# Second cross-attention: where the squared norms of the queries are made

### What does this kernel compute?

```python
def rmsnorm(x, w, eps=1e-5):
    var = jnp.mean(x * x, axis=-1, keepdims=True)
    return w * (x * jax.lax.rsqrt(var + eps))
# x: (4, 256, 512), context: (4, 64, 512); 32 query heads, 8 key/value heads, head size 128
q = (layernorm(x) @ q_proj_w.T)       # per head: (4, 256, 128)
k = (context @ k_proj_w.T)            # per head: (4, 64, 128), shared by 4 query heads
v = (context @ v_proj_w.T)
q, k = rmsnorm(q, q_norm_w), rmsnorm(k, k_norm_w)
attn = softmax(q @ k.T / sqrt(128) + mask)
x = x + tanh(g) * (attn @ v) @ o_proj_w.T
```

### What does the change do?

The queries' high part, twice that high part, and the keys now lie in one tensor (`kq`), so that one product can stream 128 columns of keys and 128 columns of queries. Each score product becomes 256 columns wide: against the keys it gives the scores, against the queries' own block it gives q q^T, whose diagonal holds the squared norms; the low part's product is with twice the high part. The transposes of the squares go away, and ScalarE's square becomes a doubling copy. VectorE multiplies the q q^T blocks (128x512 for a part) with the identity and sums them. Scores and blocks of a unit take three PSUM banks, of which the two parts share the middle one. The product of the scores with the norm moves from VectorE to GpSimd, `logit` gets two buffers, the evictions of the scores are done by part, and the order of the work within a unit is changed on all four engines.

```diff
+        kq = sb(r1, "kq", [P, K1 + 2 * Q1], F32R)
+        k1 = kq[:, 0:K1].rearrange("p (g b r n) -> p g b r n", g=2, b=BATCH, r=2)
+        q1T_hi = kq[:, K1:K1 + Q1].rearrange("p (h n) -> p h n", h=GH1)
+        q1T_2hi = kq[:, K1 + Q1:K1 + 2 * Q1].rearrange("p (h n) -> p h n", h=GH1)
-        q_sq = sb(r1, "q_sq", [P, GH1, SEQ])
-        logit = sb(r1, "logit", [P, TB * GH1, CTX])
+        logit = sb(r1, "logit", [P, 2, TB * GH1, CTX])
...
-        bank_ss = ctx.enter_context(nc.psum_tensor("bank_s", [P, 2, 512], F32))
+        bank_ss = ctx.enter_context(nc.psum_tensor("bank_s", [P, 3, 512], F32))
-        bank_o = bank("bank_o")
+        bank_o = bank_ss[:, 2, :]
...
+        def kq_moving(i, h, c, twice):
+
+            k_at = (i // BATCH % 2 * BATCH + i % BATCH) * 2 * CTX
+            q_at = K1 + twice * Q1 + h * SEQ + c * P
+            base = kq[:, k_at:k_at + P]
+            return bass.AP(base.tensor, base.offset, [base.ap[0], [q_at - k_at, 2], [1, P]])
+
+        def s1_block(i, h, c):
+
+            at = place1(h, i) % 2 * 2 * P
+            return bank_ss[:, h // 2 + c, at:at + 2 * P]
+
         def pe_s1(pe, jj, i, part, first=False):
 
-            if part == 0:
-                if not first:
-                    pe.wait_ge(b_log, nth(jj, i))
-                if i % BATCH == 0:
-                    pe.wait_ge(b_klo, group(jj, i) + 1)
-            pe.wait_ge(b_qlo, 2 * nth(jj, i) + part + 1)
+            n = 2 * nth(jj, i) + part
+            if not first:
+                pe.wait_ge(b_add, n)
+            if part == 0 and i % BATCH == 0:
+                pe.wait_ge(b_klo, group(jj, i) + 1)
+            pe.wait_ge(b_qlo, n + 1)
+            pe.wait_ge(b_q2, n + 1)
             for h in (2 * part, 2 * part + 1):
                 for c in range(TB):
-                    at = place1(h, i) * 2 * CTX
-                    for n, q in enumerate((q1T_hi, q1T_lo)):
-                        mm = pe.matmul(bank_ss[:, c, at:at + 2 * CTX], q[:, h, c * P:(c + 1) * P],
-                                       k1[:, i // BATCH % 2, i % BATCH].rearrange("p r n -> p (r n)"), start=n == 0, stop=n == 1)
-            if part == 1:
-                mm.then_inc(b_s, 1)
-
-        def pe_sqT(pe, jj, i, part, first=False):
-
-            if not first:
-                pe.wait_ge(b_ss, 2 * nth(jj, i) + part)
-            pe.wait_ge(b_qsq, 2 * nth(jj, i) + part + 1)
-            for c in range(TB):
-                for h in (2 * part, 2 * part + 1):
-                    at = (2 * c + place1(h, i) % 2) * P
-                    mm = pe.transpose(kv1_bank[:, at:at + P], q_sq[:, h, c * P:(c + 1) * P], ident[:, :])
-            mm.then_inc(b_sqT, 1)
+                    for lo, q in enumerate((q1T_hi, q1T_lo)):
+                        mm = pe.matmul(s1_block(i, h, c), q[:, h, c * P:(c + 1) * P], kq_moving(i, h, c, lo),
+                                       start=lo == 0, stop=lo == 1)
+            mm.then_inc(b_s, 1)
 
...
             pe_p1T(pe, jj, i, last)
             if ahead2:
                 pe_s1(pe, jj, i + 2, 0)
-                pe_sqT(pe, jj, i + 2, 1)
-                pe_s1(pe, jj, i + 2, 1)
                 pe_vw(pe, jj, i // 2 + 1, i % 2 * 2)
+            if ahead3:
+                pe_q1(pe, jj, i + 3, 0)
             pe_o1(pe, jj, i, 0)
             if last and i >= 6:
                 if i == 7:
                     pe.wait_ge(l_lo, 3 * NT + 2)
                 pe_ln(pe, 3, i - 6, ln3_banks)
+            if ahead2:
+                pe_s1(pe, jj, i + 2, 1)
+                pe_vw(pe, jj, i // 2 + 1, i % 2 * 2 + 1)
             if i == V1_UNITS[0]:
                 pe_v1(pe, 2 * jj + 1, 1, t1_bank)
             if not last:
...
                     pe_krow(pe, jj + 1, t1_bank)
                 if i in KT_UNITS:
                     pe_kT(pe, jj + 1, KT_UNITS.index(i), t1_bank)
+            pe_o1(pe, jj, i, 1)
             if ahead3:
-                pe_q1(pe, jj, i + 3, 0)
-            pe_o1(pe, jj, i, 1)
-            if ahead2:
-                pe_vw(pe, jj, i // 2 + 1, i % 2 * 2 + 1)
-            if ahead3:
-                pe_sqT(pe, jj, i + 3, 0)
                 pe_q1(pe, jj, i + 3, 1)
 
...
-            ac.activation(q_sq[:, 2 * part:2 * part + 2, :], src, ACT.Square).then_inc(b_qsq, 1)
             ac.activation(q1T_hi[:, 2 * part:2 * part + 2, :], src, ACT.Copy).then_inc(b_qhi, 1)
+            ac.wait_ge(b_qhi, 2 * nth(jj, i) + part + 1)
+            ac.activation(q1T_2hi[:, 2 * part:2 * part + 2, :], f32(q1T_hi[:, 2 * part:2 * part + 2, :]), ACT.Copy,
+                          scale=2.0).then_inc(b_q2, 1)
 
...
+        def s1_scores(part, r):
+
+            return bank_ss[:, part:part + 2, :].rearrange("p c (h n) -> p c h n", h=2)[:, :, :, r * CTX:(r + 1) * CTX]
+
+        def s1_logit(i, part):
+
+            return logit[:, i % 2].rearrange("p (c h) n -> p c h n", c=TB)[:, :, 2 * part:2 * part + 2, :]
+
+        def ac_cross(ac, jj, i, part, first=False):
+            if part == 0 and not first:
+                ac.wait_ge(b_exp, nth(jj, i) - 1)
+            ac.wait_ge(b_s, 2 * nth(jj, i) + part + 1)
+            ac.activation(s1_logit(i, part), s1_scores(part, 1), ACT.Copy).then_inc(b_cross, 1)
 
         def ac_exp1(ac, jj, i, first=False):
             ac.wait_ge(b_sub, nth(jj, i) + 1)
             if not first:
                 ac.wait_ge(b_norm, nth(jj, i))
-            ac.activation(prob1[:, :, :], logit[:, :, :], ACT.Exp).then_inc(b_exp, 1)
+            ac.activation(prob1[:, :, :], logit[:, i % 2], ACT.Exp).then_inc(b_exp, 1)
...
-        def ve_ss(ve, jj, i, part):
+        def ve_s1(ve, jj, i, part):
 
             n = 2 * nth(jj, i) + part + 1
-            ve.wait_ge(b_sqT, n)
-            ve.tensor_reduce(q_ss[:, :, 2 * part:2 * part + 2], kv1_bank[:, :].rearrange("p (c h n) -> p c h n", c=TB, h=2),
-                             AX_X, ALU.add).then_inc(b_ss, 1)
+            gram = bank_ss[:, part:part + 2, :].rearrange("p c (h n) -> p c h n", h=2)[:, :, :, P:2 * P]
+            eye = ident[:, :].rearrange("p (c h n) -> p c h n", c=1, h=1).broadcast_to([P, TB, 2, P])
+            ve.wait_ge(b_cross, n)
+            ve.tensor_tensor(gram, gram, eye, ALU.mult).then_inc(b_diag, 1)
+            ve.tensor_tensor(s1_logit(i, part), s1_scores(part, 0), s1_logit(i, part), ALU.add)
+            ve.wait_ge(b_diag, n)
+            ve.tensor_reduce(q_ss[:, :, 2 * part:2 * part + 2], gram, AX_X, ALU.add).then_inc(b_add, 1)
             if part == 1:
-                ve.wait_ge(b_ss, n)
+                ve.wait_ge(b_add, n)
                 ve.tensor_scalar(q_var[:, :], q_ss[:, :, :].rearrange("p c h -> p (c h)"), 1.0 / HD, EPS, ALU.mult,
                                  ALU.add).then_inc(b_var, 1)
 
-
-        def ve_log_add(ve, jj, i):
-            ve.wait_ge(b_cross, nth(jj, i) + 1)
-            l4 = logit[:, :, :].rearrange("p (c h) n -> p c h n", c=TB)
-            ve.tensor_tensor(score_parts(0), score_parts(0), l4, ALU.add).then_inc(b_add, 1)
-
-        def ve_log_rms(ve, jj, i):
-            n = nth(jj, i) + 1
-            ve.wait_ge(b_add, n)
-            ve.wait_ge(b_rms, n)
-            rms4 = q_rms[:, :].rearrange("p (c h n) -> p c h n", c=TB, n=1).broadcast_to([P, TB, GH1, CTX])
-            ve.tensor_tensor(logit[:, :, :].rearrange("p (c h) n -> p c h n", c=TB), score_parts(0), rms4,
-                             ALU.mult).then_inc(b_log, 1)
-
...
         def ve_unit1(ve, jj, i, last):
             ahead2, ahead3 = not (last and i + 2 >= UNITS1), not (last and i + 3 >= UNITS1)
+            if not (last and i + 1 >= UNITS1):
+                ve_log_max(ve, jj, i + 1)
             ve_p1T(ve, jj, i)
             if last and i >= 6:
                 ve_ln_norm(ve, 3, i - 6)
             if ahead2:
-                ve_ss(ve, jj, i + 2, 1)
+                ve_s1(ve, jj, i + 2, 0)
+                ve_vw(ve, jj, i // 2 + 1, i % 2 * 2)
             if not (last and i + 1 >= UNITS1):
                 ve_rec1(ve, jj, i + 1)
-            if ahead2:
-                ve_log_add(ve, jj, i + 2)
+            if ahead3:
+                ve_q1(ve, jj, i + 3, 0)
             ve_add1(ve, jj, i, 0)
             if last and i >= 6:
                 ve_ln_lo(ve, 3, i - 6, ln3_banks)
             if ahead2:
-                ve_log_rms(ve, jj, i + 2)
-                ve_vw(ve, jj, i // 2 + 1, i % 2 * 2)
+                ve_s1(ve, jj, i + 2, 1)
+                ve_vw(ve, jj, i // 2 + 1, i % 2 * 2 + 1)
             if not last:
                 if i == KROW_UNIT:
                     ve_kss(ve, jj + 1)
...
                     ve_knorm(ve, jj + 1)
                 if i in KT_UNITS:
                     ve_kT(ve, jj + 1, KT_UNITS.index(i), t1_bank)
-            if ahead3:
-                ve_q1(ve, jj, i + 3, 0)
-            ve_add1(ve, jj, i, 1)
-            if ahead3:
-                ve_ss(ve, jj, i + 3, 0)
-            if ahead2:
-                ve_log_max(ve, jj, i + 2)
```

(107 more changed lines are left out.)

17 lines of the change are left out of this document (1 added, 16 removed).

### What did one profiled run look like?

One profiled execution on the slowest core, in us unless ns is written; L12 is line 12 of the kernel. 1 busy time (PEld: TensorE's weight loads), 2 busy tenths in 40 slices (PEclk: granted clock), 3 DMA queues, 4 the chain that ended last, 5 costly groups with the idle time before them and its releaser, 6 DMA issues.

```text
span 1626.3 us, 24807 instructions
## 1 busy us (share of the span) xinstructions
PE 1562.8 (96%) x8728; PEld 1333.4 (82%) x8728; DVE 1051.7 (65%) x1838; ACT 789.6 (49%) x1570; POOL 479.2 (29%) x341
## 2 busy tenths in 40 slices
PE   6999999999999999998899998999999999979998
PEld 5788878888788888886688787899999999967887
DVE  5687667767687667777622418777687687774232
ACT  3455445554455445554333334555555555545443
POOL 3121111211121111110344444655655554530000
PEclk9999999999999999999899999999999999999999
DMA  6000100000000000000223333101111210102322
GB/s 190 1 26 27 40 28 27 27 27 14 29 27 27 27 26 14 27 21 0 60 83 97 96 98 91 53 27 53 54 37 39 64 39 14 23 11 62 77 69 84
DMA packets 102489, 74.58 MB, mean 46 GB/s; under 512 B 33904, under 2 KB 89200, under 8 KB 102384
## 3 DMA queue, kind: packets, MB, share of 16 engines
q1 hardware_dynamic: 102384, 73.23, 15.2%
HBM read 71.12 MB, written 2.10 MB: 45 GB/s over the span
## 4 chain that ended last, share of the span: by engine, by line
PE 62%; issue 22%; DVE 8%; POOL 4%; ACT 3%; DMA 0%; DVEq 0%; SPq 0%; POOLq 0%; ACTq 0%
PE bank_a L448 14%; PE bank_s L448 7%; PE bank_t L1302 5%; PE bank_t L1016 5%; PE bank_o L448 4%; PE bank_b L448 3%; PE bank_s L490 3%; PE bank_t L1291 3%; PE bank_s L1248 2%; PE bank_t L552 2%; PE bank_b L552 2%; PE bank_t L525 2%; PE bank_t L448 2%; PE bank_b L1016 2%; DVE vw_lo L1606 1%
## 5 line engine op out<-in xcount | busy, mean ns | idle before, releaser
L939 POOL TENSOR_TENSOR prob<-prob,ones 128x256 f32<-128x256 f32 x64 | 39.3, 615 | 621.4 <-ACT prob L697 621.4
L697 ACT ACTIVATE prob<-bank_s,nmax 128x320 f32<-128x320 f32 x256 | 133.0, 525 | 130.3 <-DVE nmax L814 130.3
L448 PE MATMUL bank_a<-xT_hi,wq_hi 128*128 128x512 f32 (+1 forms) x512 | 180.0, 352 | 1.1 <-DVE qT_lo L824 1.1
L448 PE MATMUL bank_a<-xT_hi,wq_lo 128*128 128x512 f32 (+1 forms) x512 | 173.7, 339 | 0.0
L448 PE MATMUL bank_a<-xT_lo,wq_hi 128*128 128x512 f32 (+1 forms) x512 | 173.3, 338 | 0.0
L743 ACT ACTIVATE pT_hi<-bank_t 128x512 fp32r<-128x512 f32 x188 | 106.1, 597 | 106.6 <-PE bank_t L525 101.9
L814 DVE TENSOR_REDUCE nmax<-bank_s 128x1 f32<-128x320 f32 x256 | 115.7, 486 | 32.0 <-PE bank_s L490 32.0
L525 PEld LDWEIGHTS bank_t<-ident,prob 128*128 128x128 f32 x752 | 89.8, 141 | 24.7 <-issue 6.6
L525 PE MATMUL bank_t<-ident,prob 128*128 128x128 f32 x752 | 104.8, 275 | 5.5 <-issue 4.7
L842 DVE SCALAR_TENSOR_TENSOR x_sb<-bank_b,gain,x_sb 128x512 f32<-128x512 f32 x128 | 95.2, 744 | 19.1 <-PE bank_b L552 19.0
L448 PEld LDWEIGHTS bank_a<-xT_hi,wq_lo 128*128 128x128 f32 x512 | 96.6, 189 | 12.0
(11 more groups left out here) (287 smaller groups left out, 4714.4 us busy)
## 6 DMA issues: line engine op xcount, KB each, us to landing
stage<-in_wq SPq DMA_DIRECT2D x16, 512.0 KB, 3.7
stage<-in_wo SPq DMA_DIRECT2D x16, 512.0 KB, 3.8
stage<-in_wq1T SPq DMA_DIRECT2D x16, 512.0 KB, 3.6
stage<-in_wo1T SPq DMA_DIRECT2D x16, 512.0 KB, 3.7
stage<-in_wg0T SPq DMA_DIRECT2D x22, 256.0 KB, 2.9
stage<-in_wu0T SPq DMA_DIRECT2D x22, 256.0 KB, 3.3
stage<-in_wd0T SPq DMA_DIRECT2D x22, 256.0 KB, 3.4
stage<-in_wg1T SPq DMA_DIRECT2D x28, 128.0 KB, 2.3
```

The costliest lines, as they stand in the source:

```text
L448: mm = pe.matmul(out_ap, a(c), b(c), start=first and c == chunks[0] and n == 0, stop=last and c == chunks[-1] and n == len(passes) - 1)
L697: ac.activation(prob[:, i % 2, j, 0:KVL0], bank_s[j % 2][:, 0:KVL0], ACT.Exp, bias=nmax[:, j:j + 1], accum_out=rsum[:, i % 2, j:j + 1]).th ...
```

### What were the times without the change?

| | before |
|---|---|
| time, median of 3 runs (us) | 1629.14 (1628.72 to 1630.0) |
| the profiled execution: its time / its span (us) | 1629.05 / 1626.3 |
| granted TensorE clock, share of full speed | 0.992 |
| busy over the span: PE / PEld / DVE / ACT / POOL (us) | 1562.8 / 1333.4 / 1051.7 / 789.6 / 479.2 |
| busy in the 100 us from 1020 to 1120: PE / PEld / DVE / ACT / POOL (us) | 97.11 / 90.09 / 77.65 / 55.59 / 61.45 |
| transposes of the normed probabilities `prob1n` (4 per unit): first and last start (us) | 1023.6, 1455.5 |
| GpSimd, one operation on 128x512 in SBUF: mask / subtraction and product (ns) | 1289 / 1046 |
| GpSimd, `q_rms` from `q_var` (ns) | 1647 |
| TensorE's idle time before the transposes of `prob1n`, from 1020 to 1440, for VectorE's `v_lo` (us) | 3.9 |

### Did it help?

The kernel now needs 1.8% less time.

| | before | after |
|---|---|---|
| time, median (us) | 1628.93 (1628.62 to 1630.0) | 1599.71 (1598.1 to 1599.98) |
| ratio, with 95% interval | | 0.9816 (0.9804 to 0.9828) |
| the profiled execution's span (us) | 1626.3 | 1596.3 |
| granted TensorE clock | 0.992 | 0.991 |
| a plain unit of the second attention, from one set of `prob1n` transposes to the next (us) | 13.40 | 12.49 |

The changed kernel takes 29.2 us less, 1.8%. The forecast was 1610 us, with 1600 to 1626 as its range: the right direction, but 10 us too little, and just outside.

The account below looks back on a forecast made before the run. The prediction took TensorE to bound the second attention: 1629 us, less 19 for its shorter stream, less 4 for removed waits, plus 4 for new waits on VectorE, gave 1610 us, 8 times in 10 between 1600 and 1626.

Parts of the forecast that it names:

- TensorE bounds the second attention: Second attention: TensorE is busy 97.11 of 100 us, VectorE 77.65, so what leaves TensorE's stream shortens a 13.9 us unit.
- Eight transposes are 0.76 us, the widening 0.16 us, a net 0.6 us a unit: TensorE, second attention: a unit sheds 0.76 us of transposes, gains 0.16 us from sixteen wider products; net 0.6 us.
- its sum held 19 us: TensorE's stream in the second attention: net 0.6 us a unit, times 32 units, gives 19 us less.
- The waits for `q1T_lo` and `v_lo` would give 3 to 5 us: TensorE, second attention: the 4.5 us `q1T_lo` wait largely goes, with part of `v_lo`'s 3.9; 3 to 5 us gained.
- 4 less 4: Second attention's waits: 4 us gained from those removed, 4 us given back for TensorE's new waits on VectorE's additions.
- VectorE and GpSimd stay under the bound: Second attention, per unit: VectorE goes from 10.9 to 11.7 us of some 13.2, GpSimd from about 8.6 to 9.7; both fit.
- The short waits that it brought: Second attention: the single output bank makes TensorE wait for VectorE's additions; 4 us given back.
- The way to a slower kernel, a unit held by VectorE's chain at 14.2 us: Second attention: VectorE falls behind GpSimd's longer chain, units wait over 1 us; about 1639 us; chance of slower 0.12.

### Why was the prediction too small?

The main cause of the gain is TensorE's stream in the steady units of the second attention. Over 29 units it got 31.9 us shorter, with the granted clock at 1.00 in both kernels: about 19 us by the transposes' own time, less the widening, and about 13 us by waits that the new order removed (the split is an estimate from the prices of single products, the sum is measured). Both shares are needed together: with the transposes alone taken out, the kernel before lost 8 us (ratio 0.9951); with one value-weight product put ahead of the second part's scores, it lost 12 us (0.9928); with both it lost 32 us (0.9802), 12 more than the two added. Over the 29 units the traces have 4.7, 9.8 and 25.6 us for the three; the whole change has 31.9 there. It also removes TensorE's wait for `v_lo`, the low part of the values, which those edits leave in place, seven times with some 0.9 us recorded.

**TensorE bounds the second attention: right.** It was recorded busy for 97 to 98 of 100 us in the steady units and is for 99 to 100 now. Eight transposes put back into the changed kernel as extra work made a plain unit 0.65 us longer.

**Eight transposes are 0.76 us, the widening 0.16 us, a net 0.6 us a unit: right as the difference of two full streams, wrong as what taking them out gives.** The widening measured 0.1 us: sixteen products take 1.97 us with 256 columns, 1.88 with 128. But half of the transposes stood in a wait. Without them a plain unit went from 13.40 to 12.97 us and no further, since the score products behind them had to wait for `q1T_lo`, the low part of the queries, anyhow. The 0.76 us come only with an order in which that wait is filled. The change brings both, so its sum held 19 us for a reason that the prediction didn't name.

**The waits for `q1T_lo` and `v_lo` would give 3 to 5 us: this step failed, by its size.** The prediction took the idle time that the trace records, 4.5 us in 30 units, or 0.15 us each. The distance between starts was the measure: 0.78 us from four transposes to the next product, where four transposes take 0.36 to 0.38, so 0.42 us of standing still. Filling that place alone gave 0.42 us a plain unit. The wait for `v_lo` was under-read in the same way, at 3.9 us recorded, and went whole where the prediction had only part of it go: the queries' products ahead of it took 3.68 us in place of 2.96 until the next start, 0.72 us, seven times, and the unit with `pe_v1` got shorter by 1.86 us where a plain one did by 0.91. Together the waits gave some 13 us net of the new ones, where the prediction had 4 less 4. An estimate from the starts agrees: 23 waits for `q1T_lo`, each 0.26 us longer than recorded, are about 10 us, seven for `v_lo` 5 us, and the new waits for VectorE cost about 3.7 us of it. The reason lies in the record: a product's row ends at a modelled time, 0.28 us behind its start, while the next start on a full engine comes after 0.11 or 0.12 us. By the Trainium skill, "Perfetto Trace Analysis", section "Tensor Engine Instruction (MATMUL, LD_WEIGHTS)", the end time of a product is estimated from its size and not observed. This trace agrees: recorded idle of 0.16 us stands where the starts show 0.42.

**VectorE and GpSimd stay under the bound: right.** VectorE went to 86 of 100 us, with the product with the identity at 0.69 us and the sum at 0.68; GpSimd to 71. The short waits that it brought were put at 4 us. Without the product with the identity the changed kernel took 7 us less, 3.7 of them in the 29 steady units and 1.6 in the way to the first of them. So that is what VectorE's product costs, and not the 1.4 us a unit by which VectorE's work is shorter then.

**The way to a slower kernel, a unit held by VectorE's chain at 14.2 us: didn't happen.** TensorE's recorded waits for VectorE are 2.7 us in all between 1020 and 1410 us. Before the second output product of a plain unit 0.41 us lie between two starts where a full stream has 0.23.

**What the sum left out.** Two stretches, ahead of the steady units and behind them, and the granted clock has a part in both:

```profile
1010.00:1014.00 4.00, 4.00 (x22) 3.71 (x19) 3.25 (x7) 1.94 (x4) 2.34 (x2) 0.57 0.00 0
1010.00:1014.00 4.00, 4.00 (x33) 3.87 (x32) 3.71 (x6) 3.51 (x6) 2.98 (x4) 1.00 0.00 0
...
1455.00:1460.00 5.00, 2.39 (x14) 1.73 (x13) 3.97 (x10) 1.54 (x2) 0.70 (x1) 1.00 0.24 54
1424.00:1430.00 6.00, 3.81 (x12) 2.72 (x11) 3.95 (x10) 1.54 (x2) 0.69 (x1) 0.50 0.19 44
```

(The kernel before, then the changed one, twice; the columns are length, busy time and number of instructions of PE, PEld, DVE, ACT and POOL, granted clock, DMA share, GB/s.)

The first unit begins 3.7 us earlier. From the same product for the keys at 983 us to the first `prob1n` transposes the kernel before takes 40.8 us and the changed one 36.7. It isn't chance: the kernel before with one value-weight product moved takes 40.8 us too, without its transposes 39.0, and the changed kernel with the last exponential moved 37.0. So the missing transposes give about 1.7 us there. The rest goes with the new order of the first units. All four profiled executions with the old order have TensorE at the lower of its two levels, 1.2 GHz, for 3.4 us from about 1011 us on (in the kernel before behind a recorded wait of 2.02 us for the layer normalisation), and none of the four with the new order has it (1.60 us of wait at that place in the changed kernel). How much of the rest is the clock's wasn't tested.

The last two units and the way to the end give back 5.7 us. 2.5 of them are ScalarE's order: in the last unit but one the exponential of the last unit ran behind the evictions of the layer normalisation, at 1419.7 us, and moved ahead of them it made that unit 12.21 us in place of 14.75. About 1.0 us more is TensorE's wait for `p1T_lo`, the low part of the transposed probabilities, in that unit, 5.15 us recorded in place of 4.15. And from the last `prob1n` transposes to the last ones of the layer normalisation TensorE takes 6.7 us in place of 5.2, at a granted clock of 0.50 where it had been 1.00. The clock fell behind a recorded wait of 2.78 us for VectorE's `x_sb`, which the kernel before doesn't have there; no run took that wait out by itself.

So 19 (products) + 13 (waits) + 4 (ahead of the first unit) - 6 (the end) gives the 30 us between the two spans. The last two nearly cancel; that 1610 us missed is the waits' doing.

### What carries over to other kernels?

On TensorE measure a wait by the distances between starts, against the distance of the same products in a full stream; the recorded idle time was 0.16 of 0.42 us at one place here, and 0.56 of 0.72 us at another. Before work is taken out of a bound engine's stream, look at what stands behind it: work that lies in a wait is free, and removing it gives nothing until something else fills the place. Try the reordering by itself first: one swapped line gave 0.7% here with all the work kept.

### What did the runs show of the hardware?

- A split fp32r product with 128 columns starts 0.11 us before the next one, with 256 columns 0.12 us. The second 128 columns, with another 128x128 block as their source, are almost free: 0.1 us for sixteen products.
- A set of four 128x128 transposes takes 0.36 us to the next start, and the product behind it then takes 0.20 us until the one after, in place of 0.12.
- A wait of some 1.4 us on TensorE can cost more than itself. Behind each of three such waits (1.24 us recorded) in the kernel without the transposes the granted clock fell; behind the first it was 0.60 over 4 us, and six 512-column products took 2.56 us in place of 1.39. It doesn't always: behind 1.37 us recorded at 1029.5 us in the changed kernel it stayed at 1.00.
- Two loops with nearly the same number of instructions can behave differently where they begin anew. With eight transposes a unit in the changed kernel's order, TensorE stood still for up to 2.3 us where the loop began anew, with nothing in the trace that it waited for, 7.3 us in all. Neither the kernel before nor the changed one shows that, though the kernel before has as many products, 8728. One pass of the loop has 1696 recorded instructions of TensorE with the waits, 1687 in the kernel before. The Trainium skill, "Runtime: NRT & Kernel Launch", section "Instruction fetch mechanics", says that a taken branch whose target isn't among the pages held makes the engine fetch it by DMA before it goes on. The place of the waits, and 77 packets for instructions in place of 58, agree with it; no run varied the length of the loop's body.
